# Softmax denominators of an attention stage: part of the exponentials summed on VectorE in f32, and the visits to the weighted sums regrouped

**Trace summary.** The page is one execution under the profiler, slowest core; times in us unless marked ns, Lnnn a source line. Parts: engine busy times, 40 slices in busy tenths (PEclk is TensorE's granted clock), DMA queues, the critical chain, the costliest instruction groups (busy, mean ns, idle before and its releaser), DMA issues.

```text
span 2831.4 us, 48114 instructions; the slowest of 8 cores (2824.1 to 2831.4 us)
## 1 busy us (share of the span) xinstructions
PE 2756.1 (97%) x18306; PEld 1154.5 (41%) x18306; DVE 1066.4 (38%) x1316; ACT 1463.9 (52%) x1348; POOL 269.7 (10%) x381
## 2 busy tenths in 40 slices
PE   5989999999999999999999998999999999999998
PEld 3533333333333333333333333344444444444443
DVE  6822343343443443433433432562232323223233
ACT  5977666666666666666666667524223031322301
POOL 2420111111111111111111110000000000000000
PEclk9999999999999999999999999999999999999999
DMA  9811212222222222112112115718447172644714
GB/s 275 251 19 27 40 35 41 39 35 46 34 38 45 33 42 40 20 25 40 20 25 40 20 25 113 257 40 270 138 134 223 56 231 71 212 145 134 223 46 177
DMA packets 160154, 263.76 MB, mean 93 GB/s; under 512 B 86382, under 2 KB 94140, under 8 KB 147388
## 3 DMA queue, kind: packets, MB, share of 16 engines
q1 hardware_dynamic: 150268, 224.95, 27.0%
q0 software_dynamic: 9664, 35.73, 7.9%
HBM read 261.95 MB, written 20.71 MB: 100 GB/s over the span
## 4 chain that ended last, share of the span: by engine, by line
PE 93%; DMA 2%; ACT 2%; issue 2%; DVE 1%; SPq 0%; POOL 0%; ACTq 0%; POOLq 0%; DVEq 0%
PE PSA L1005 34%; PE PSA L1225 11%; PE PSA L1174 11%; PE PSA L1181 11%; PE PSA L1056 10%; PE PSA L1081 8%; PE PSA L1087 4%; PE PSA L1128 3%; DMA xst<-xb 2%; ACT pt L901 1%; ACT lnst L874 1%; DMA featsT<-featd 1%; PE PSA L979 0%; DVE stat L655 0%; PE PSA L1025 0%
## 5 line engine op out<-in xcount | busy, mean ns | idle before, releaser
L901 ACT ACTIVATE pt<-PSA,biasB 128x1024 bf16<-128x1024 f32 x1024 | 1084.7, 1113 | 542.9 <-PE PSA L1056 484.5
L1005 PE MATMUL PSA<-lnxT,wb 128*128 128x512 bf16 x4352 | 1004.9, 380 | 4.3 <-DVE kqm L634 3.2
L1005 PEld LDWEIGHTS PSA<-lnxT,wb 128*128 128x128 bf16 x4352 | 399.6, 98 | 549.9 <-issue 122.1
L1056 PE MATMUL PSA<-qq,kk 64*128 64x512 bf16 x2048 | 323.0, 383 | 18.9 <-ACT pt L901 15.4
L1081 PE MATMUL PSA<-pt,vv 128*32 128x512 bf16 x4096 | 313.0, 382 | 3.9 <-DMA vv<-vts 3.3
L1174 PE MATMUL PSA<-ln2xT,wgb 128*128 128x512 bf16 x1408 | 311.2, 379 | 3.2 <-ACT wgb L910 1.9
L1181 PE MATMUL PSA<-ln2xT,wub 128*128 128x512 bf16 x1408 | 311.2, 379 | 0.0
L959 ACT ACTIVATE gsil<-PSA,sgc 128x1024 bf16<-128x1024 f32 x44 | 49.1, 1116 | 487.7 <-PE PSA L1174 487.7
L618 DVE TENSOR_SCALAR kk<-PSA,bks 64x512 bf16<-64x512 f32 x226 | 168.0, 743 | 278.9 <-PE PSA L1005 274.8
L810 DVE SCALAR_TENSOR_TENSOR gub<-PSA,suc,gsil 128x1024 bf16<-128x1024 f32 x44 | 56.5, 1284 | 444.1 <-PE PSA L1181 444.1
L625 DVE TENSOR_SCALAR vts<-PSA,bvs 128x512 bf16<-128x512 f32 x120 | 90.0, 750 | 347.7 <-PE PSA L1005 347.7
(11 more groups left out here) (107 smaller groups left out, 1506.1 us busy)
## 6 DMA issues: line engine op xcount, KB each, us to landing
wdi<-wd SPq DMA_DIRECT2D x44, 1024.0 KB, 5.7
xst<-xb SPq DMA_DIRECT2D x32, 1024.0 KB, 10.7
wb<-wq POOLq DMA_DIRECT2D x16, 512.0 KB, 5.6
wob<-wo POOLq DMA_DIRECT2D x16, 512.0 KB, 6.0
owbf<-wob SPq DMA_DIRECT2D x4, 2048.0 KB, 22.0
out<-res SPq DMA_DIRECT2D x8, 1024.0 KB, 3.9
wb<-wk POOLq DMA_DIRECT2D x15, 512.0 KB, 5.6
wb<-wv POOLq DMA_DIRECT2D x15, 512.0 KB, 5.3
```

The lines of the kernel that those rows point to most:

```text
L901: e.activation(out=pt[b % 4][:, qh * TO:(qh + 1) * TO], in_=bkf(2 * qh, 2), func=AF.Exp, bias=biasB[w % 2][:, x // 16:x // 16 + 1], scale= ...
L1005: m = e.matmul(ps.rearrange("p (i t) -> p i t", t=128), wt[:, fi * 128:(fi + 1) * 128], lnx4[:, i, :, fi, :], start=(fi == 0), stop=(fi == ...
L1056: t = e.matmul(bkf(2 * qh + th), kk[w % 2][r:r + 64, c:c + 128], qq[w % 2][h][r:r + 64, qh * 512:(qh + 1) * 512], start=True, stop=True)
```

**Timings so far.**

| what | value |
|---|---|
| time, median of 3 runs | 2832.7 us |
| profiled execution: its own time | 2832.92 us |
| profiled execution: span of the slowest core, core 1 | 2831.4 us |
| spans of the 8 cores | 2824.1 to 2831.4 us |
| mean granted TensorE clock of the cores | 0.995 to 0.997 |
| TensorE matmul busy | 2756.1 us (97%) |
| ScalarE busy | 1463.9 us (52%) |
| VectorE busy | 1066.4 us (38%) |
| GpSimd busy | 269.7 us (10%) |
| TensorE in the chain of waits that ended last | 93% |

**Task.**

```python
def to_heads(t):
    return t.reshape(B, S, 32, 64).transpose(0, 2, 1, 3)
q, k, v = (to_heads(q), to_heads(k), to_heads(v))          # q = layernorm(x) @ Wq + bq, and so on
scores = jnp.einsum('bdsh,bdth->bdst', q, k) / SCALE
weights = jax.nn.softmax(scores, axis=-1)                  # exp over a sum of exp: the sum is the change's matter
feats = jnp.einsum('bdst,bdth->bdsh', weights, v)
...
x = x + feats.transpose(0, 2, 1, 3).reshape(B, S, F) @ Wo + bo
x = x + ffn(layernorm(x))                                  # gate and up, silu, product, down
```

**Modification.** In 184 of the 512 blocks (12 of 32 in the 14 middle pairs, 8 of 32 in the first and last pair) the four denominator matmuls are gone. VectorE adds the exponentials of these blocks into an f32 tile acc (one instruction for the first block of a head, two for each other one, of 128 x 1024 elements). At the end of each head TensorE reduces acc over the partitions with four f32 matmuls (`totals`) into the same bank. Visits are at every fourth block in middle pairs and at every second in the first pair and in the second half of the last. The projections are spread over 24 gaps of 12 matmuls in middle pairs. There are five pt tiles in place of four; the room comes from a smaller scratch for DMA descriptors. The features go to memory in another layout, in two transfers for each head, and come back in one transfer for each of two parts. Two early weight loads are issued later. Some hunks that only name the new semaphores and views are cut.

```diff
@@ -32,8 +32,13 @@
-VISIT = (0, 3, 6, 9, 12)
-GAPS = [x for x in range(32) if x % 16 not in VISIT]
+def visit(b):
+    w, x = b // 32, b % 32
+    return x % (2 if w == 0 or (w == NP - 1 and x >= 16) else 4) == 0
+GAPS = [[x for x in range(32) if not visit(32 * w + x)] for w in range(NP)]
 LATE = 64
@@ -58,10 +63,10 @@
 MAIN = [g for part in PARTS for g in part] + STREAM
 VORD = [[i for (p, w, i, _) in MAIN if (p, w) == (x, "v")] for x in range(NP)]
 RND = ["QAB", "ABQ"] + ["QAB"] * (NP - 2)
-ROUND_AT = {6: (1, "A"), 12: (1, "B"), 19: (1, "Q")}
-T_AT = {21: 1}
+ROUND_AT = {4: (1, "A"), 12: (1, "B"), 20: (1, "Q")}
+T_AT = {23: 1}
 for _p in range(2, NP):
-    ROUND_AT.update({32 * (_p - 1) + _x: (_p, _r) for _x, _r in ((16, "Q"), (25, "A"), (28, "B"))})
+    ROUND_AT.update({32 * (_p - 1) + _x: (_p, _r) for _x, _r in ((16, "Q"), (24, "A"), (28, "B"))})
     T_AT[32 * (_p - 1) + 30] = _p
 SQUARES = {13: (0, (0, 2)), 14: (0, (1, 3)), 24: (1, (0, 2)), 28: (1, (1, 3))}
@@ -74,12 +79,12 @@
 def target(b):
-    w, k = b // 32, len([x for x in GAPS if x <= b % 32])
+    w, k = b // 32, len([x for x in GAPS[b // 32] if x <= b % 32])
     if w == 0:
-        return (FIRST * k + 21) // 22
+        return 12 + ((FIRST - 12) * k + 15) // 16
     if w == NP - 1:
         return FIRST + (w - 1) * PER + min(LATE, 8 * k)
-    return FIRST + (w - 1) * PER + (PER * k + 21) // 22
+    return FIRST + (w - 1) * PER + (PER * k + 23) // 24
 def rounds(order):
@@ -140,6 +145,13 @@
     EV0.append(EV0[-1] + (0 if _a else EVAC[_w]))
     EA0.append(EA0[-1] + (EVAC[_w] if _a else 0))
 LASTG = [GIX[(p, w, i)] for p in range(NP) for (w, i) in (("q", 1), ("k", 7), ("v", 7))]
+SUMMED = [b % 4 < (2 if b % 32 >= 16 and 1 <= b // 32 < NP - 1 else 1) for b in range(NB)]
+SUMS = [0]
+for _b in range(NB):
+    SUMS.append(SUMS[-1] + ((1 if _b % 16 == 0 else 2) if SUMMED[_b] else 0))
 FN = list(range(NH - 1)) + [NH + 2, NH + 6]
@@ -151,7 +163,7 @@
 def aside(b):
-    return (60 * len([x for x in GAPS if 17 <= x <= b - 32 * (NP - 1)]) + 10) // 11
+    return (60 * len([x for x in GAPS[NP - 1] if 17 <= x <= b - 32 * (NP - 1)]) + 7) // 8
@@ -163,7 +175,7 @@
 def build():
-    nc = bass.Bass("TRN2", target_bir_lowering=False)
+    nc = bass.Bass("TRN2", target_bir_lowering=False, dynamic_dma_scratch_size=8192)
     xb = nc.dram_tensor("xb", [TB, D], F32, kind="ExternalInput")
     wq = nc.dram_tensor("wq", [16, 128, D], F32, kind="ExternalInput")
@@ -183,10 +195,10 @@
     out = nc.dram_tensor("out", [TO, D], F32, kind="ExternalOutput")
     WT = {"q": wq, "k": wk, "v": wv}
-    featd = nc.dram_tensor("featd", [2, 2, NP, 64, 512], BF16)
+    featd = nc.dram_tensor("featd", [NP, 128, TO], BF16)
     wob = nc.dram_tensor("wob", [4, 128, 16 * 512], BF16)
-    PB = 16512
+    PB = 8320
     off = [PB]
     def alloc(name, shape, dtype, at=None):
@@ -256,6 +268,8 @@
     rcp = alloc("rcp", [128, 512], F32)
     fst = [alloc("fst0", [128, 512], BF16), alloc("fst1", [128, 512], BF16)]
     sq += [alloc("sq2", [128, 512], BF16), alloc("sq3", [128, 512], BF16)]
+    pt += [alloc("pt4", [128, 2 * TO], BF16)]
+    acc = alloc("acc", [128, TO], F32)
     assert off[0] <= 229344, off[0]
...
@@ -393,8 +411,12 @@
             turn_values(0, g)
         def spill(p, h):
             e.wait_ge(v_fn, FN[2 * p + h + 1])
-            e.dma_start(out=featd[h, :, p], in_=fst[h][:, :]).then_inc(d_f[h], 16)
+            for f in range(2):
+                r = 64 * h + 32 * f
+                e.dma_start(out=featd[p][r:r + 32, :].rearrange("r (q t) -> q r t", q=2),
+                            in_=fst[h][64 * f:64 * f + 64, :]).then_inc(d_f[h], 16)
         def load_wo(f):
             e.dma_start(out=owbf[f][:, :], in_=wob[f]).then_inc(d_wo[f], 16)
@@ -413,13 +435,8 @@
                         in_=xb[i * 128:(i + 1) * 128, :]).then_inc(d_res[i], 16)
         def load_features(a0, a1):
-            for h in range(2):
-                for f in range(2):
-                    r = 64 * h + 32 * f
-                    e.dma_start(out=fts3[r:r + 32, a0:a1, :].rearrange("r a (q t) -> r a q t", q=2),
-                                in_=featd[h, f, a0:a1].rearrange(
-                                    "a (q r) t -> r a q t", q=2)).then_inc(d_ft, 16)
+            e.dma_start(out=fts3[:, a0:a1, :],
+                        in_=featd.ap().rearrange("a p t -> p a t")[:, a0:a1, :]).then_inc(d_ft[a0 // 8], 16)
@@ -434,7 +451,7 @@
         turn_values(w, late[2])
         e.wait_ge(p_mm, GIX[(w, "v", 3)] + 1)
         for h in range(2):
-            e.wait_ge(d_f[h], 16 * w)
+            e.wait_ge(d_f[h], 32 * w)
         load_features(0, 8)
         turn_values(w, late[3])
         load_features(8, w)
@@ -558,9 +575,9 @@
         for s in range(32):
             scale_shift(s)
-            if s < 3:
-                load_weight(0, "qkv"[s])
-            if s == 5:
+            if s in (2, 4, 5):
+                load_weight(0, "q" if s == 2 else "k" if s == 4 else "v")
+            if s == 8:
                 load_weight(1, "k")
             if s == 12:
                 load_weight(1, "q")
@@ -694,6 +711,19 @@
                 e.tensor_tensor(out=rcp[r:r + 64, :], in0=bkf(5)[64 - r:128 - r, :], in1=rcp[r:r + 64, :],
                                 op=ALU.add).then_inc(v_sm, 1)
+        def accumulate(b):
+            x = pt4[b % 5]
+            e.wait_ge(a_ex, 2 * b + 2)
+            if b % 16 == 0:
+                if b >= 16:
+                    e.wait_ge(p_to, b // 16)
+                e.tensor_tensor(out=acc3, in0=x[:, :, 0, :], in1=x[:, :, 1, :], op=ALU.add).then_inc(v_ac, 1)
+                return
+            for th in range(2):
+                e.wait_ge(v_ac, SUMS[b] + th)
+                e.tensor_tensor(out=acc3, in0=acc3, in1=x[:, :, th, :], op=ALU.add).then_inc(v_ac, 1)
         def divide(d, k):
             p, h = d // 2, d % 2
             if k < 2:
@@ -705,7 +735,7 @@
             e.wait_ge(v_av, 2 * (d + 1))
             if p < NP - 1:
                 if p >= 1:
-                    e.wait_ge(d_f[h], 16 * p)
+                    e.wait_ge(d_f[h], 32 * p)
                 e.tensor_tensor(out=fst[h][:, :], in0=avs[:, :], in1=rcp[:, :],
                                 op=ALU.mult).then_inc(v_fn, 1)
                 return
@@ -738,6 +768,8 @@
         for b in range(NB):
             w, x = b // 32, b % 32
+            if b >= 1 and SUMMED[b - 1]:
+                accumulate(b - 1)
             if b >= 16 and b % 16 == 0:
                 copy_out(b // 16 - 1)
             for (p, kind, i) in ENDS[b]:
@@ -896,9 +928,11 @@
             for qh in range(2):
                 i = 2 * b + qh
                 e.wait_ge(p_qk, i + 1)
-                if b >= 4:
-                    e.wait_ge(p_av, b - 3)
-                e.activation(out=pt[b % 4][:, qh * TO:(qh + 1) * TO], in_=bkf(2 * qh, 2), func=AF.Exp,
+                if b >= 5:
+                    e.wait_ge(p_av, b - 4)
+                    if SUMMED[b - 5]:
+                        e.wait_ge(v_ac, SUMS[b - 4])
+                e.activation(out=pt[b % 5][:, qh * TO:(qh + 1) * TO], in_=bkf(2 * qh, 2), func=AF.Exp,
                              bias=biasB[w % 2][:, x // 16:x // 16 + 1], scale=1.0).then_inc(a_ex, 1)
             if x == 31 and w + 1 < NP:
                 bias(w + 1)
@@ -1078,16 +1112,27 @@
                 for qh in range(2):
                     for f in range(2):
                         r = 64 * f + 32 * qh
-                        e.matmul(bkf(4)[r:r + 32, :], vv[w % 2][:, c + 32 * f:c + 32 * f + 32],
-                                 pt[b % 4][:, qh * TO + th * 512:qh * TO + (th + 1) * 512],
+                        t = e.matmul(bkf(4)[r:r + 32, :], vv[w % 2][:, c + 32 * f:c + 32 * f + 32],
+                                     pt[b % 5][:, qh * TO + th * 512:qh * TO + (th + 1) * 512],
                                  start=(j == 0 and th == 0), stop=(j == 15 and th == 1))
-            for qh in range(2):
-                for th in range(2):
-                    r = 64 * th + 32 * qh
-                    t = e.matmul(bkf(5)[r:r + 32, :], ones32[:, :],
-                                 pt[b % 4][:, qh * TO + th * 512:qh * TO + (th + 1) * 512],
-                                 start=(j == 0), stop=(j == 15))
+            if not SUMMED[b]:
+                for qh in range(2):
+                    for th in range(2):
+                        r = 64 * th + 32 * qh
+                        t = e.matmul(bkf(5)[r:r + 32, :], ones32[:, :],
+                                     pt[b % 5][:, qh * TO + th * 512:qh * TO + (th + 1) * 512],
+                                     start=all(SUMMED[b - j:b]), stop=(j == 15))
             t.then_inc(p_av, 1)
+        def totals(d):
+            e.wait_ge(v_ac, SUMS[16 * d + 16])
+            for s in range(2):
+                for qh in range(2):
+                    r, c = 64 * s + 32 * qh, 256 * s
+                    t = e.matmul(bkf(5)[r:r + 32, c:c + 256], onesf[:, 0:32],
```

(23 more changed lines are left out.)

**After the run.** About level: a run takes 0.3% more time than it did.

The changed kernel takes 2840.2 us against 2832.5 us, a ratio of 1.003 with a 95% interval from 1.0018 to 1.0041: a little slower, where 2805 us and a gain were forecast. In some executions the cores of a die ran at a lower granted clock and took longer: the ratios here leave these out, and so does the time of the experiment that leaves out most additions, of which only two other executions are left.

The account below looks back on a forecast made before the run. TensorE was taken as the limit in middle pairs, busy 597.84 of 600 us. From 2832.7 us, less 24 and 9, plus 5, it forecast about 2805 us, in 8 cases of 10 between 2784 and 2828 us.

Parts of the forecast that it names:

- What TensorE saves: Middle pairs: 168 groups of denominator matmuls removed, 36 us; f32 matmuls added, 0.4 us a head, 12 us; net 24 us less.
- the strongest argument for a slower kernel: Head ends: f32 matmuls one after another at half pace, 1.7 us a head, 48 us; banks 0.5 us late; about 2850 us.
- What the additions cost TensorE: Middle pairs: 22 additions, 27 us a pair, fit VectorE's 63 idle us; 5 us in all charged for projections held up.
- the number of shape changes is equal: TensorE: changes of tile shape number the same as before, two a block; no gain or cost counted.
- The first and last pair: Evener visits win back some 9 us of TensorE's 15.4 us waiting for exponentials; nothing counted for the 16 removed groups.

**Why the prediction was wrong.**

The main cause of the outcome: on VectorE the change puts each block's additions ahead of the emptying of the banks that TensorE's projections wait for. In the trace VectorE ran them in that order, so three times in each of the 14 middle pairs TensorE stood still, 1.75, 0.79 and 0.75 us in one pair, 46.3 us in all by the list of waits and 51.2 us by the starts of the matmuls. With only the order on VectorE turned round, so that emptying comes first, the kernel took 2799.6 us instead of 2840.2 us; with the additions left out it took 2787 us (all but the first addition of each head).

- **What TensorE saves: right.** The denominator matmuls of a block cost 0.216 us, and the four f32 matmuls at the end of a head 0.43 us, near the 0.4 that the prediction set between 0.22 and 1.7 us without a row to decide it: four of them go on together. (28 heads at 0.4 us are 11.2 us, where it put 12.) The sum forecast 24 us for the middle pairs; a kernel with these parts but hardly any additions spent 24.3 us less there than one with the same grouping and all denominators on TensorE. So of the strongest argument for a slower kernel, f32 matmuls at half pace that go one after another, 1.7 us a head, the half pace came true and the one after another did not; the other part of it, banks emptied late by 0.5 us a head, came out at 1.8 us a head.
- **What the additions cost TensorE: the step that failed.** The prediction compared totals. VectorE was idle 61% of the middle pairs, the additions would need 27 us of a pair's 63 idle ones, "so it fits", with 5 us in all for banks emptied late, a figure that no row was behind. They did fit: VectorE was busy 70.0 of 106.3 us of a pair, 29 us more than before. But at the head of a pair's second half VectorE already had copies, a division and emptyings to do close together, and at the end of the pair a chain of short steps with TensorE. There additions of 1.2 us each went into TensorE's time. The term measured 12.97 + 38.44 = 51.4 us in place of 5: 38 us go with the place ahead of the emptying, and 13 us were left with the emptying first. Of these 13 us, 12.7 are again one wait a pair, 0.90 us from start to start, for an emptying behind additions.
- **That the number of shape changes is equal, and so the regrouping gives nothing in middle pairs: incomplete.** The counts were equal, but a middle pair without the sums took 104.43 us in place of 105.21 us, 12 us in all, as three short delays, together 0.73 us a pair, vanished. In two of them TensorE's scores came late because ScalarE had waited for a free tile pt, as it did for 58.2 us in all before the change and not at all with five tiles and the new visits. This gain was not forecast. It hid part of the loss: if the parts add, the changed kernel would be slower by about 20 us without it, in place of 8 (an estimate).
- **The first and last pair: the size nearly right, in part by luck.** Nine microseconds were forecast from fewer waits for the exponentials. The two pairs shortened by 4.3 + 3.3 = 7.6 us, and by 4.4 + 3.0 us in the kernel with the new grouping and no sums. In the first pair the waits for exponentials fell from 8.9 to 5.8 us. In the last pair they rose from 6.0 to 9.0 us, and what vanished were two waits for data, 3.3 us for the transposed values and 2.3 us for the features. The total of the waits for exponentials in the whole run is 15.4 us before and after, so the forecast came near for another reason than its own. The clock has a part in the 7.6 us too: worked out from the mean granted clock (0.98, then 1.00 in the first pair; 0.92, then 0.94 in the last), TensorE spent 3.4 us less at its lower level, 1.2 GHz, in each of the two pairs, which is worth at most 1.7 us in each (an estimate). Ahead of the first pair it had waited 34.2 us for ScalarE before the change and 29.0 us after; in the last pair the two waits for data were gone. What raised the clock was not tested.

The sum by measured terms: -12.1 - 24.3 + 51.4 in the middle, -7.6 at the ends, +0.5 elsewhere, is +7.9 us, and the span grew from 2831.4 to 2839.3 us.

The slowing of additions by GpSimd was not what made the three waits of the changed kernel: the additions right ahead of them took 1.23 to 1.28 us each, the duration without overlap. It does enter the 10.2 us that are left in the kernel with the emptying first. There four additions in a row, beside two squares on GpSimd, took 6.51 us in place of 4 x 1.23, and the emptying behind them let TensorE wait 0.73 us (timeline of that kernel, all engines):

```profile
828.67 6.51 DVE L725 TENSOR_TENSOR acc<-acc,pt 128x1024 f32<-128x1024 f32 x4
828.85 3.93 POOL L533 TENSOR_TENSOR sq<-kk 128x512 bf16<-128x512 bf16 x2 [1.28 <-DVE kk L635]
...
835.22 1.53 DVE L635 TENSOR_SCALAR kk<-PSA,bks 64x512 bf16<-64x512 f32 x2
...
837.01 0.40 PE L1013 MATMUL PSA<-sq,halves 128*32 128x512 bf16 x4 [0.73 <-DVE kk L635]
```

Without the 1.6 us of slowing the emptying would have been done before TensorE came to need it (an estimate from these rows). So these 13 us may be due to the squares or to the place of these four additions as well as to their number; neither the squares elsewhere nor a third order was tried.

**What to carry to other kernels.**

When work moves to an engine that is idle most of the time, look for what that engine does just before the limiting engine waits for it, and put the new work behind that in its queue; the idle share says only that the work fits somewhere. Here the same additions cost 51 us in the middle pairs ahead of the emptying of the banks and 13 us behind it. And price each part of a compound change by itself: here a gain of 36 us on TensorE in the middle pairs (12 from the grouping, 24 from the matmuls saved) was more than eaten by a loss of 51 us, and the total of +8 us showed neither.

**What the runs showed of the hardware.**

Additions on VectorE with both inputs in SBUF and squares on GpSimd slow each other. In the changed kernel, worked out from the trace's records, an addition of 128x1024 took a median of 1.226 us with no square beside it and 1.854 us with one beside it for over half its time, up to 2.06 us; a square of 128x512 took 1.04 us alone and 2.01 us with an addition beside it. In the kernel with the emptying first, an addition that had begun 0.18 us ahead of a square kept its 1.225 us while the square took 1.95 us, and the next addition took 1.88 us. From the kernel before to the changed one the mean of the squares of kk rose from 1038 to 1727 ns. The Trainium skill, GPSIMD Engine Reference, section Specifications, says that the SBUF interfaces are shared with VectorE and that VectorE instructions with two SBUF inputs contend; the trace agrees, and these durations are its price here.

The four f32 matmuls with 32 columns of weights and 256 columns of data leave eight records and take 0.432 us together: per column of data four times as long as the bf16 ones beside them (four matmuls of 512 columns in 0.216 us). They go on side by side as these do: in the trace their records come as two groups of four, 0.216 us apart, and within a group the starts are 3 to 5 ns apart.
